# A five-layer graph network on one core: own-row loads deeper, sum table zeroed in five parts, two third-stage tables merged, two small moves

### Which function is being tuned?

```python
h = relu(layernorm(x)); x = x + L0(h)   # five GAT layers, with edge features
h = relu(layernorm(x)); x = x + L1(h)   # one GAT layer with 4 heads
h = relu(layernorm(x)); x = x + L2(h)   # tanh(segment_sum(h[dst], src) @ nbr_w + b) + h @ self_w
h = relu(layernorm(x)); x = x + L3(h)   # three SAGE layers, 128 -> 256 -> 256 -> 128

def gat(x, src, dst, ea, ...):          # src, dst with self loops
    h = x @ W
    s = leaky_relu((h @ a_src)[src] + (h @ a_dst)[dst] + (ea @ We) @ a_edge)
    alpha = softmax of s over the edges of one dst
    return segment_sum(h[src] * alpha, dst) + b

def sage(h, Ws, Wn, b):
    return relu(h @ Ws + (segment_sum(h[src], dst) / deg) @ Wn + b)
```

### What was edited?

- `prepare_weights`: the edge features are loaded before the weights, and VectorE clears their tile in GpSimd's place.
- `first_own_rows`: six input buffers in place of two, means and roots one pair of groups further ahead, and ScalarE issues the stores.
- `clear_sums`: the table of sums by source is zeroed by a fifth at the start of each of the five `gather_sources`, on ScalarE's queue, in place of whole at the end of the first on SyncE's.
- `gat_messages`, l = 5: VectorE weighs the source rows, in place of GpSimd.
- `nodes_sage` and `sage_edges`: the third features, normed (r3) and plain (x3), lie side by side in one table of 256 columns. Pass s = 0 gathers both for the destinations with one row, and stores the plain half; pass s = 1 gathers no plain rows any more.

```diff
@@ prepare_weights
-            for dst, src in loads:
-                sp.dma_start(dst, src).then_inc(S("w_in"), 16)
             sp.wait_ge(S("ea_clear"), 1)
             ...
+            for dst, src in loads:
+                sp.dma_start(dst, src).then_inc(S("w_in"), 16)
 ...
-            pool.memset(eat[:], 0.0).then_inc(S("ea_clear"), 1)
+            v.memset(eat[:], 0.0).then_inc(S("ea_clear"), 1)
@@ first_own_rows
+DEEP = 6
+        xd = [st.enter_context(nc.sbuf_tensor(f"{S.tag}_xd{i}", [P, K4, D], F32)) for i in range(DEEP)]
+        ln = Norm(st, nc, S, "ln", DEEP)
 ...
+            for g in range(d.EM):
+                if g >= DEEP:
+                    sp.wait_ge(S("r"), g + 1 - DEEP)
+                sp.dma_start(xd[g % DEEP][:], edge_rows(c.XD, g)).then_inc(S(f"xd_in{g % DEEP}"), 16)
+                if g % d.U == d.U - 1:
+                    j = g // d.U
                     sp.dma_start(c.G[:, j * w:(j + 1) * w]...
-                for g, b in pair(m - 2) if m else ():
-                    sp.wait_ge(S("rows"), g + 1)
-                    sp.dma_start(edge_rows(own_table(c, 0), g), rows[b][:]).then_inc(S(f"rows_out{b}"), 16)
 ...
-            norms(pair(0))
+            norms(0)
+            norms(2)
             for m in range(0, d.EM, 2):
                 ...
-                norms(pair(m + 2))
+                norms(m + 4)
 ...
-            apply(pair(0))
+            roots(0)
+            roots(2)
+            apply(0)
             for m in range(0, d.EM, 2):
-                apply(pair(m + 2))
+                apply(m + 2)
+                roots(m + 4)
                 for g, b in pair(m):
                     ...
+                    act.wait_ge(S("rows"), g + 1)
+                    act.dma_start(edge_rows(own_table(c, 0), g), rows[b][:]).then_inc(S(f"rows_out{b}"), 16)
@@ clear_sums, gather_sources
-    parts = range(0, total, 64)
-    for g in parts:
-        n = min(64, total - g)
-        sp.dma_start(c.NS.rearrange("(p a) f -> p a f", p=P)[:, g:g + n, :], ...
-    sp.wait_ge(S("sums_clear"), 16 * len(parts))
+    share = -(-total // 5)
+    a, b = share * (l - 1), min(share * l, total)
+    act.dma_start(c.NS.rearrange("(p a) f -> p a f", p=P)[:, a:b, :], ...
 ...
-            if l == 1:
-                clear_sums(sp, c, S)
 ...
+            clear_sums(act, c, S, l)
             nodes.scalar(act)
+            act.wait_ge(S("sums_clear"), 16)
@@ gat_messages
-                weigh(m + 2, ahead)
+                if l < 5:
+                    weigh(m + 2, ahead)
 ...
-                    if l == 0:
+                    if l in (0, 5):
                         weigh_source(v, m + 2 + b, b)
@@ nodes_sage
+        rx = each("rx", [P, K4, 2 * D])
+        r3, x3, r3T = [t[:, :, 0:D] for t in rx], [t[:, :, D:2 * D] for t in rx], rT
 ...
-                table(gb, 1, "x3", x3, c.X3, 2, "front_st")
-                table(gb, 2, "r3", r3, c.R3, 2, "front_st")
+                table(gb, 1, "r3", rx, c.RX, 1, "front_st")
@@ sage_edges
-    table = (c.R3, c.H[0], c.H[1])[s]
+    table = (c.RX.rearrange("n (a f) -> (n a) f", a=2), c.H[0], c.H[1])[s]
-        hd, xd = two("hd", [P, K4, D]), two("xd", [P, K4, D])
+        hd, xd = two("hd", [P, K4, 2 * D]), two("xd", [P, K4, D])
-        second = {0: (hd, c.R3, "own_turned"), 1: (xd, c.X3, "xd_free")}.get(s)
 ...
-                    if second:
-                        rows_d, table_d, free = second
-                        pool.wait_ge(S(free), g + 1)
+                    if s == 0:
+                        pool.wait_ge(S("own_turned"), g + 1)
+                        pool.wait_ge(S("xd_free"), g + 1)
                         pool.sem_inc(S("pool_pass"), 1)
                         for k in range(K4):
-                            pool.indirect_dma_start(out=rows_d[b][:, k, :], out_offset=None, in_=table_d,
+                            pool.indirect_dma_start(out=hd[b][:, k, :], out_offset=None, in_=c.RX,
 ...
-                if s == 1:
+                if s == 0:
                     ...
-                        sp.dma_start(edge_rows(c.XD, g), xd[b][:]).then_inc(S(f"xd_out{b}"), 16)
+                        sp.dma_start(edge_rows(c.XD, g), hd[b][:, :, D:2 * D]).then_inc(S(f"xd_out{b}"), 16)
```

More of the change, by code:

```diff
@@ L1029, in two @@
             return [st.enter_context(nc.sbuf_tensor(f"{S.tag}_{name}{i}", shape, dt)) for i in range(2)]
-        xd, r, rows, rT = two("xd", [P, K4, D]), two("r", [P, K4, D]), two("rows", [P, K4, D]), two("rT", [P, MAC])
-        ln = Norm(st, nc, S, "ln", 2)
+        r, rows, rT = two("r", [P, K4, D]), two("rows", [P, K4, D]), two("rT", [P, MAC])
+        xd = [st.enter_context(nc.sbuf_tensor(f"{S.tag}_xd{i}", [P, K4, D], F32)) for i in range(DEEP)]
+        ln = Norm(st, nc, S, "ln", DEEP)
         jobs = PoolJobs(st, nc, c, S, 4, rows=False)
@@ L1047, in _, with norms @@
             w = d.U * K4 * D
[L1048 to L1054, removed]
+            for g in range(d.EM):
[4 more added lines that the diff above has]
+                    j = g // d.U
                     sp.dma_start(c.G[:, j * w:(j + 1) * w].rearrange("p (m f) -> p m f", f=K4 * D),
                                  base[:, j * d.U:(j + 1) * d.U, :]).then_inc(S("base_in"), 16)
-                for g, b in pair(m - 2) if m else ():
-                    sp.wait_ge(S("rows"), g + 1)
-                    sp.dma_start(edge_rows(own_table(c, 0), g), rows[b][:]).then_inc(S(f"rows_out{b}"), 16)
             sp.wait_ge(S("base_in"), 16 * (d.EM // d.U))
-            for b in range(2):
-                sp.wait_ge(S(f"rows_out{b}"), 16 * ((d.EM + 1 - b) // 2))
         @block.vector
         def _(v):
-            def norms(gb):
-                for g, b in gb:
-                    v.wait_ge(S(f"xd_in{b}"), g // 2 * 16 + 16)
+            def norms(m):
+                gb = [(g, g % DEEP) for g, b in pair(m)]
+                for g, u in gb:
+                    v.wait_ge(S(f"xd_in{u}"), g // DEEP * 16 + 16)
                 if gb:
                     ln.vector(v, gb, xd)
-            norms(pair(0))
+            norms(0)
+            norms(2)
             for m in range(0, d.EM, 2):
@@ L1077, in _, with roots, apply @@
                     v.tensor_copy(rT[b][:], psT[b][:]).then_inc(S("rT"), 1)
-                norms(pair(m + 2))
+                norms(m + 4)
         @block.scalar
         def _(act):
[L1082 to L1085, removed]
+            def roots(m):
+                for g, b in pair(m):
+                    ln.root(act, g % DEEP, g)
+            def apply(m):
+                for g, b in pair(m):
                     if g >= 2:
                         act.wait_ge(S("turned"), g - 1)
-                    ln.apply(act, b, g, r[b], xd[b], S("r"))
-            apply(pair(0))
+                    ln.apply(act, g % DEEP, g, r[b], xd[g % DEEP], S("r"))
+            roots(0)
+            roots(2)
+            apply(0)
             for m in range(0, d.EM, 2):
-                apply(pair(m + 2))
+                apply(m + 2)
+                roots(m + 4)
                 for g, b in pair(m):
@@ L1097, in _, with turns @@
                     act.activation(own_scores(c, 1)[:, g * K4:(g + 1) * K4, :], psR[b][:, :, D:D + 2], ACT.Copy).then_inc(S("rows_read"), 1)
+                    act.wait_ge(S("rows"), g + 1)
+                    act.dma_start(edge_rows(own_table(c, 0), g), rows[b][:]).then_inc(S(f"rows_out{b}"), 16)
+            for b in range(2):
+                act.wait_ge(S(f"rows_out{b}"), 16 * ((d.EM + 1 - b) // 2))
         @block.tensor
         def _(pe):
-            def turns(gb):
-                for g, b in gb:
+            def turns(m):
+                for g, b in pair(m):
                     pe.wait_ge(S("r"), g + 1)
@@ L1106, in turns @@
                     turn(pe, psT[b], r[b], c.ident[:], S("turned"))
-            turns(pair(0))
+            turns(0)
             for m in range(0, d.EM, 2):
-                turns(pair(m + 2))
+                turns(m + 2)
                 for g, b in pair(m):
@@ L1115, in first_own_rows, with clear_sums @@
     S.end()
-def clear_sums(sp, c, S):
+def clear_sums(act, c, S, l):
     total = c.d.NP // P + K4
-    parts = range(0, total, 64)
-    for g in parts:
-        n = min(64, total - g)
-        sp.dma_start(c.NS.rearrange("(p a) f -> p a f", p=P)[:, g:g + n, :],
-                     c.zero[:].rearrange("p (a f) -> p a f", a=1).broadcast_to([P, n, D])).then_inc(S("sums_clear"), 16)
-    sp.wait_ge(S("sums_clear"), 16 * len(parts))
+    share = -(-total // 5)
+    a, b = share * (l - 1), min(share * l, total)
+    act.dma_start(c.NS.rearrange("(p a) f -> p a f", p=P)[:, a:b, :],
+                  c.zero[:].rearrange("p (a f) -> p a f", a=1).broadcast_to([P, b - a, D])).then_inc(S("sums_clear"), 16)
 BATCHES = (5, 5, 5, 5, 5, 5, 5, 5, 4, 2, 2, 1)
@@ L1601, in _ @@
                     pool.dma_start(scrap[b][:], c.ident[:, 0:1]).then_inc(S(f"put{b}"), 16)
-            weigh(0, tuple(range(min(2, d.EM))))
```

(23 more changed lines are left out.)

### What did one profiled run look like?

How to read it: one execution, slowest core, us unless ns; L and a number is a source line. 1 busy time by engine, 2 the same in 40 slices (tenths; PEclk the granted TensorE clock), 3 DMA queues, 4 the chain that set the end, 5 groups by cost and what they waited for, 6 DMA issues and landing times. The chain is left out here.

```text
span 8194.2 us, 102673 instructions
## 1 busy us (share of the span) xinstructions
PE 5141.7 (63%) x25189; PEld 3614.7 (44%) x25189; DVE 4532.5 (55%) x12619; ACT 2835.3 (35%) x6245; POOL 4043.8 (49%) x3946
## 2 busy tenths in 40 slices
PE   0688723534675757645724344499999766688665
PEld 0466522522443435344413344477777544344333
DVE  3455422846787878866755444466666433333343
ACT  0466523133262534433500122366666411101000
POOL 4555260675264554711648788400000277666677
PEclk9999856877898979877865667799999878889777
DMA  2344332615734536234314333355555344566544
GB/s 69 127 163 135 97 88 98 206 54 166 216 103 139 151 89 201 82 123 135 91 58 124 72 61 61 81 188 193 193 186 193 140 163 162 186 221 215 165 144 132
DMA packets 774181, 1121.17 MB, mean 137 GB/s; under 512 B 122060, under 2 KB 386012, under 8 KB 773886
## 3 DMA queue, kind: packets, MB, share of 16 engines
q1 hardware_dynamic: 439104, 689.59, 25.9%
q0 software_dynamic: 145328, 236.76, 11.7%
q10 hardware_dynamic: 189552, 192.73, 6.7%
HBM read 547.64 MB, written 578.72 MB: 137 GB/s over the span
## 5 line engine op out<-in xcount | busy, mean ns | idle before, releaser
L1347 POOL DMA_INDIRECT source_rows<-hp_table,idxE x980 | 973.5, 993 | 414.9 <-issue 296.6
L1532 POOL TENSOR_TENSOR msg_gw<-source_rows,alpha 128x512 f32 (+1 forms) x245 | 269.3, 1121 | 842.8 <-PE msg_psA L1783 614.6
L2003 POOL COPY sagen_x_kept<-sagen_x 128x512 f32<-128x512 f32 x98 | 85.9, 917 | 1169.2 <-DVE sagen_fin L2104 1128.1
L2423 ACT ACTIVATE sage_new<-sage_psO,bcol 128x512 f32<-128x512 f32 x245 | 157.8, 685 | 1280.6 <-PE sage_psO L2485 1280.6
L2365 DVE TENSOR_TENSOR sage_gw<-sage_ring,invdeg 128x1024 f32<-128x1024 f32 (+1 forms) x147 | 153.9, 1048 | 729.2 <-DMA sage_ring<-hidden_table,idxS 494.6
L2484 PE MATMUL sage_psO<-sage_own,Ws 128*128 128x512 f32 x784 | 462.1, 674 | 90.1 <-DVE sage_rows L2386 76.0
L1955 PE MATMUL bysrc_ps<-bysrc_r,bysrc_same 128*128 128x128 f32 x1568 | 291.9, 372 | 356.4 <-ACT bysrc_r L470 344.3
L1782 PE MATMUL msg_psA<-ident,msg_gw 128*128 128x128 f32 x1176 | 324.8, 311 | 287.0 <-POOL msg_gw L1532 154.2
L2274 POOL DMA_INDIRECT sage_ring<-hidden_table,idxS x392 | 385.5, 984 | 140.3 <-issue 116.1
L1955 PEld LDWEIGHTS bysrc_ps<-bysrc_r,bysrc_same 128*128 128x128 f32 x1568 | 282.8, 284 | 365.7 <-issue 357.2
L2485 PE MATMUL sage_psO<-sage_agg,Wn 128*128 128x512 f32 x784 | 430.0, 632 | 0.0
(11 more groups left out here) (392 smaller groups left out, 15064.8 us busy)
## 6 DMA issues: line engine op xcount, KB each, us to landing
hp_table<-chain_hp SPq DMA_DIRECT2D x294, 256.0 KB, 2.5
msg_hd<-hp_table SPq DMA_DIRECT2D x294, 256.0 KB, 3.0
hp_table<-msg_rows ACTq DMA_DIRECT2D x245, 256.0 KB, 5.0
hidden_table<-sagen_h0row SPq DMA_DIRECT2D x98, 512.0 KB, 2.8
hidden_table<-sagen_h1row SPq DMA_DIRECT2D x98, 512.0 KB, 4.3
h_of_dst_T<-sage_new ACTq DMA_DIRECT2D x196, 256.0 KB, 3.3
hidden_table<-sage_rows ACTq DMA_DIRECT2D x98, 512.0 KB
sage_own<-h_of_dst_T SPq DMA_DIRECT2D x196, 256.0 KB, 3.3
```

The lines of the kernel that those rows point to most:

```text
L1347: pool.indirect_dma_start(out=rows[:, m * K4 + k, :], out_offset=None, in_=c.HP[l], in_offset=bass.IndirectOffsetOnAxis(ap=column(c.idxE, ...
L1532: eng.tensor_tensor(gw[b][:].rearrange("p (a f) -> p a f", f=D // H), chunk(c.G, g, MAC).rearrange("p (a f) -> p a f", f=D // H), chunk(c. ...
```

### What were the times without the change?

| | |
|---|---|
| median of 3 runs | 8207.38 us (8202.65 to 8212.43) |
| the profiled execution: time, span | 8196.91 us, 8194.2 us |
| TensorE busy | 5141.7 us (63%) |
| VectorE busy | 4532.5 us (55%) |
| GpSimd busy | 4043.8 us (49%) |
| ScalarE busy | 2835.3 us (35%) |
| mean granted TensorE clock | 0.825 of full speed |

### Faster or slower?

Change in run time: -3.6%.

The kernel after the change takes 7913.07 us (median of 4 runs, 7904.47 to 7920.68) against 8205.01 us (4 runs) for the kernel before on the same chip: a ratio of 0.9644, 95% interval 0.9628 to 0.9661, 292 us less. The range of the prediction held it; the forecast of the sum was 264 us.

A forecast was written before the change was run, and what follows sets the result against it. The prediction gave each block its own limit (a latency loop in the own rows, GpSimd in the last message pass and first SAGE pass) and added up blocks: minus 264 us, about 7943 us, range 7860 to 8035 us; faster 0.94.

The forecast's parts named there:

- Own rows: Block first_own_rows: a loop of latencies over 25 pairs, 15 us a pair, falls to 10 us: minus 120 us.
- Zeroing of the sum table: First gather block, held open by the zeroing; fifths beside the node pass are mostly hidden: minus 58 us.
- Last message pass: Messages, l = 5: GpSimd, the limit, loses 49 multiplications, 52 us; VectorE's chain with the scatters gets tight: minus 42 us.
- First SAGE pass: Pass s = 0, held by GpSimd: as many calls, but wider rows and a store before a buffer comes free: plus 15 us.
- forecast way to a slower kernel: Store wait moves to first SAGE pass, second stays long, zeroings stall ScalarE, own rows keep their loop: about 8300 us; slower 0.03.
- Second SAGE pass: Pass s = 1: GpSimd loses 206 us of gathers and 144 us idle; TensorE is next: from about 605 us only minus 55.
- Start of the program and dense SAGE pass: Program start and dense SAGE pass change by a few us: minus 4 us together.

### Why was the prediction right, and which terms were off?

**The main cause.** The change gains 292 us, and the new block for the own rows of the destinations is 174 us of it: with that block alone exchanged the old kernel took 8018.67 us in place of 8192.38. In the old block a pair of groups went round in 16.1 us on average: SyncE issued a load only behind the stores of an earlier pair, VectorE waited 5.1 us a pair for it (126.8 us in all), and ScalarE could not apply the norm until means and roots of that same pair were made. The new block goes round in 8.84 us. Both of its ideas take effect, and each alone gets most of the gain: with deep loads, and the stores on ScalarE's queue, but means and roots as before the kernel took 8061.57 us (131 us less), with means and roots further ahead but late loads 8053.81 us (139 us less). The second leaves the wait for the load standing (130 us on VectorE), a round before its result is wanted, where it costs 35 of the 174 us. The other parts were not run by themselves; what they gained is told by the times of their blocks, into each of which only one of these edits falls.

**The sum.** The total came nearer than its terms, and that is in part luck: by the block times the own rows gained 51 us more than forecast and the first SAGE pass 18 us more, while the second SAGE pass gained 33 us less and the last messages 8 us less.

**Own rows, predicted -120 us, measured -171.** The mechanism was right, a loop of latencies; the size was too small, by two errors. The block was read as 25 rounds of 15 us, 375 us; it was 403.5, since the rounds of its first half took 17.9 us. The new round was put at 10 us a pair and is 8.84.

**Zeroing of the sum table, predicted -58 us, measured -60.** Before, seven transfers in a row held the first gather block open by themselves. After, the four gather blocks that follow, with a fifth each, are not longer: 2116.8 us before and 2117.0 after, from the attention of l = 1 to that of l = 5. The prediction took something off for ScalarE's queue; the issue took it 0.42 us each time.

**Last message pass, predicted -42 us, measured -34.** GpSimd lost 49 multiplications, 51 us and 3 us of waits before them, and the chain of VectorE got as tight as was said: TensorE's wait for VectorE's scans rose from 20 to 131 us, and GpSimd now waits 18 us for VectorE's sums, where it was 5.5. The prediction let 10 of its 52 us go for this tighter chain; it was 20: GpSimd's scatter calls took 211 us where they took 201, and the idle time before them rose from 61 to 71 us.

**First SAGE pass, predicted +15 us, measured -3.** The prediction added time for wider rows and for a store before a buffer comes free. Wider rows did not make a gather call longer (955 ns against 973), although the DMA engines' share rose from 0.47 to 0.63, and the buffers were free in time: GpSimd waited for no store. So the forecast way to a slower kernel, in which GpSimd's 92 us of waits for stores move from the second pass into this one, did not come about.

**Second SAGE pass, predicted -55 us, measured -22.** This is the term that promised too much. GpSimd's gathers of plain rows went, and that TensorE's round with VectorE would be next was right: GpSimd, the limit before, now stands 301 us waiting for VectorE. But 55 us was more than that round left, and the pass was read as 605 us where it was 625.7. The ledger of TensorE in this pass: its waits for the gathered and weighed rows fell from 68 to 19 us, its waits for VectorE's copies rose from 72 to 88, and its matmuls, as many as before, took 494 us in place of 482, as the granted clock fell from 0.89 to 0.85: -49 + 16 + 12 is -21 us. The Trainium skill, "TensorE: Matmul & The Clock Gate", part 1 on the clock gate, says that the engine's clock is halved when it has been idle and comes back with work. The trace agrees: after 3.7 us of waiting a couple of matmuls took 2.07 us, later ones 1.02, which are the levels of 1.2 and 2.4 GHz, and 22 of the pass's 24 rounds began so. The prediction had no term for this. A run that only changed VectorE's order in this pass, so that a group's copies come right behind its scans, confirms what the limit was: the wait for the copies went from 88 to 30 us, the clock from 0.85 to 0.98, the matmuls from 494 to 431 us, and the kernel became some 107 us faster still.

**Start of the program and dense SAGE pass, predicted -4 us together, measured +1.6 up to the own rows and +2.2 in the dense pass.** The edge features came earlier and the weights later; VectorE's wait for the weights went from 34 to 94 us and that for the features vanished. GpSimd's gathers of destination rows, with 66 us of waits for their stores before and 67 after, are the last work of that first block, and they did not get shorter.

What stays open: why the old round was longer in the first half of its block (GpSimd's scatters run beside it just there, but no run took them away), and the 4 us by which the last SAGE pass, whose code is the same, got longer.

### What carries over to other kernels?

In a block where no engine is busy more than a third, follow one round through the timeline and list what stands one behind the other in it; whatever can be made a whole round earlier leaves it, and then even a late transfer costs less. Take the mean of the round over the whole block: one pair out of its faster half made the wait 4.3 us, where the mean was 5.1. Two cures of one round do not add up: each alone brought three quarters or more of the whole. When a queue is relieved, the next limit decides; if that is TensorE standing a few microseconds in each round, count its clock with the wait: here shorter waits gave 59 us by themselves and 64 us more through the clock.

### What did the runs show of the hardware?

In these two traces the issue of a long zeroing held its queue when another stood right in front of it, and not otherwise. SyncE's timeline in the kernel before, and ScalarE's in the kernel after:

```profile
1973.50 87.59 SPq L1124 DMA_DIRECT2D sum_by_src<-zero  x7
```

```profile
1569.19 0.42 ACTq L1131 DMA_DIRECT2D sum_by_src<-zero  x1
```

Six transfers of 4 MB and a short one took 87.6 us to issue one behind the other: the first 0.39 us, each of the six behind it 13.4 to 15.6 us, the short one too. Each of the five single ones of 5 MB took 0.42 us, and ScalarE went on with its work. The Trainium skill, "DMA: Bandwidth & Descriptors", section "Issuing engines are not separate DMA queues", says that issuing from more engines saves only the time of issuing, since all share the same 16 DMA engines. Here issuing was the long part, 87.6 us on one queue; how much of the gain is due to the other queue and how much to the place beside the node pass is not shown, as no run tried the fifths on SyncE's queue.

A GpSimd gather call of 128 rows took the same 0.95 us (median) for 512 B and for 1 KB rows, so for GpSimd a row of twice the width was free in the first SAGE pass, while a second gather had cost it 206 us of calls in the second. TensorE's waits for the landing of these rows rose a little, from 93 to 99 us.
